# Second cross attention: stacked queries and keys laid by DMA through DRAM instead of by selection matmuls

## The chip, the core and the metric

One core of a Trainium2 chip runs the whole kernel. The metric is device time in microseconds, less is better. The engines are TensorE (PE; its weight loads are listed as PEld), VectorE (DVE), ScalarE (ACT), GpSimd (POOL) and SyncE (SP, whose queue issues most DMAs). TensorE's granted clock has two levels, 2.4 GHz (1.00 in the profile) and 1.2 GHz (0.50).

## What is computed

A block of 8 batches, 256 rows, width 256, with four residual steps: a cross attention, a routed expert layer, a second cross attention and a layer with sign weights. The change is in the third:

```
h = layernorm(x)
q, k, v = h @ Wq + bq, ctx @ Wk + bk, ctx @ Wv + bv         # 16 heads of 16 columns
scores = q k^T / 4 + rel_bias                               # per head, 256 x 256
x = x + tanh(g) * (softmax(scores) v @ Wo + bo)
x = x + tanh(g') * (layernorm(x) @ sign(W)^T)
```

## The kernel before

The four steps run one after the other. The last stage, `xattn1`, holds the second attention and the sign layer. It works in *slots*, one per batch b (0 to 7), and each slot is written out as 16 heads h. At head h TensorE issues the scores of head h + 2, every fourth time the product with the values (L2216), the transpositions of head h's probabilities (`turn_probs`, L2198), and then what the table `USES` puts at this head. VectorE adds the bias and takes the maximum of head h + 1 (L1966), ScalarE makes the exponentials (L2059), and the transposed probabilities are copied to SBUF by ScalarE, or for the heads of `BY_DVE` by VectorE. The scores of the next batch's heads 0 and 1 are issued at heads 14 and 15, so the slots run into each other.

`USES` gives for each piece of other work its name, whether it is for the next batch, its head, one of three PSUM work banks, and the lag in heads after which ScalarE and VectorE empty the bank. `ctx` and `x` are transpositions, `k`, `q`, `v` and `y` projections, `oj0`, `oj1` and `o` belong to the attention's output, `x3` and `ff` to the sign layer of the batch before. All engines follow this written order; nothing is reordered, and each engine waits for semaphores in place.

Products with float32 accuracy are made from two rounded parts: ScalarE rounds to a high part, VectorE subtracts it for the low part. For the scores, each head's 16 columns of queries and keys are needed as 64 stacked rows, made of four blocks of 16: queries as (high, high, low, low), keys as (high, low, high, low). One matmul over 64 rows then gives all four partial products. `stacked` holds eight pairs of heads as [128, 8, 256], double-buffered by batch.

The stacks are laid by *selection matmuls* (L2161): for each pair of heads two matmuls with 0/1 matrices `sel` (set up on GpSimd at the end of the expert stage, L1316 to L1321) lay the parts into a PSUM bank. `k0` to `k3` and `q0` to `q3` are eight such uses of a batch, each with four matmuls, and ScalarE copies each bank into `stacked` (L2048).

On SP, `load` brings a batch's context, `store` writes a batch's result. On GpSimd, `gather` fetches the expert outputs of a batch by indirect DMA and `combine` sums them.

Ahead of slot 0, `IN_FIRST` lists the work on batches 0 and 1 that is done before the first scores.

Of the kernel before, what the change touches and what calls it, by code (L numbers as in the profile page):

```python
# [23 lines left out]
def flamingo_kernel(  # L24
# [26 lines left out]
    scratch_rinv = nc.dram_tensor("scratch_rinv", [2, H0 // 2, S], F32, kind="Internal").ap()  # L51
    scratch_xe = nc.dram_tensor("scratch_xe", [E * CAP, D], F32, kind="Internal").ap()
    scratch_oe = nc.dram_tensor("scratch_oe", [E * CAP, D], F32, kind="Internal").ap()

    with stack as keep:
# [29 lines left out]
        sel = {n: [sb(f"sel{n}_{part}", [P, 4, 2, 4, DK], F32R) for part in ("hi", "lo")] for n in ("q", "k")}  # L85
# [335 lines left out]
def xattn0(nc, keep, env):  # L421
# [23 lines left out]
    with ExitStack() as phase:  # L445
# [88 lines left out]
        x_updated = sem("x_updated")  # L534
# [150 lines left out]
        def _(dve):  # L685
# [43 lines left out]
            def take(name, b):  # L729
# [13 lines left out]
                elif name[0] == "y":  # L743
# [5 lines left out]
                    if t == T - 1:  # L749
                        wait_emptied(dve, "y0", b)  # L750
                        wait_emptied(dve, "y1", b)
                        dve.sem_inc(x_updated, 1)
# [363 lines left out]
def moe(nc, keep, env):  # L1116
# [13 lines left out]
    l1_parts, swT, sel, b_cols, b_neg, bv_row, bo1_g = (env[k] for k in ("l1_parts", "swT", "sel", "b_cols", "b_neg", "bv_row", "bo1_g"))  # L1130
# [15 lines left out]
    with ExitStack() as phase:  # L1146
# [131 lines left out]
        def _(pool):  # L1278
# [34 lines left out]


            blocks = {("q", 0): (0, 1), ("q", 1): (2, 3), ("k", 0): (0, 2), ("k", 1): (1, 3)}
            for n, part in blocks:  # L1316
                nc.gpsimd.memset(sel[n][part][:].bitcast(F32), 0.0).then_inc(w2_hi, 1)
            pool.wait_ge(w2_hi, E + 4)
            for (n, part), at in blocks.items():
                for k in at:  # L1320
                    nc.gpsimd.tensor_copy(sel[n][part][:, :, :, k, :], ident[:].rearrange("p (m h i) -> p m h i", m=4, h=2)).then_inc(w2_hi, 1)  # L1321
# [281 lines left out]
def xattn1(nc, keep, env):  # L1603
# [7 lines left out]
    w2, swT, sel, b_cols, b_neg, bv_row, bo_g = (env[k] for k in ("l1_parts", "swT", "sel", "b_cols", "b_neg", "bv_row", "bo1_g"))  # L1611
# [9 lines left out]
    BY_DVE = (1, 4, 7, 10, 13)  # L1621
    WORK = 3

    with ExitStack() as phase:
# [38 lines left out]
        USES = (("ctx", True, 0, 0, 2), ("oj0", False, 2, 1, 1), ("oj1", False, 3, 2, 1), ("k", True, 3, 0, 2), ("x", True, 4, 1, 2),  # L1663
# [6 lines left out]
                 "weight_copied", "combined", "summed", "x2_ready", "xb_ready", "xn_ready", "scores_ready", "biased", "probs_ready", "turned",  # L1670
                 "pT_act", "pT_dve", "pv_ready", "o_parts_out", "rinv_ready", "v_ready", "own_front_rstd",
                 "own_late_rstd", "x3_ready", "x3n_ready", "fin_ready")
        (own_front, own_late, own_combine, f_moments, f_rstd, l_moments, l_rstd, index_copied, weight_copied, combined, summed,
         x2_ready, xb_ready, xn_ready, scores_ready, biased, probs_ready, turned, pT_act, pT_dve, pv_ready, o_parts_out, rinv_ready,
         v_ready, own_front_rstd, own_late_rstd, x3_ready, x3n_ready, fin_ready) = [sem(n) for n in names]
        ready = {u[0]: sem(f"{u[0]}_in_bank") for u in USES if len(u[0]) != 2 or u[0][0] not in "qk"}
        stack_in_bank = sem("stack_in_bank")
        STACKS = [u[0] for u in USES if u[0] not in ready]
        hi_out = {n: sem(f"{n}_hi_out") for n in ("ctx", "k", "o", "x3", "x", "q")}
        bank_free = [sem(f"bank_free{i}") for i in range(WORK)]  # L1680
        ctx_loaded = env["ctx_loaded"]
# [4 lines left out]
        c_rows = ctx_in.rearrange("b (t p) d -> b p t d", p=P)  # L1686
        out_rows = out.rearrange("b (t p) d -> b p t d", p=P)
# [13 lines left out]
        FIRST = [u[0] for u in USES if u[1] and u[0][0] not in "xq"] + [u[0] for u in USES if u[1] and u[0][0] in "xq"]  # L1701
# [48 lines left out]
        def _(sp):  # L1750
# [7 lines left out]
            for b in (1, 2, 3):  # L1758
                sp.wait_ge(ready["ctx"], b)
                load(b)  # L1760
# [525 lines left out]
```

## Time and profile before

| | us |
|---|---|
| runs of the kernel, median of 3 | 1037.44 (1032.82 to 1040.31) |
| the profiled execution | 1040.8 |
| its span, first to last instruction | 1039.1 |
| TensorE busy in the span | 952.7 (92%) |
| mean granted clock of TensorE | 0.964 |

Times in the profile count from the first instruction. The last stage begins near 700.7 us; its first scores are issued at 737.5, and slot 7 ends with the kernel. A span of a matmul in the list is longer than the time it holds the engine, as matmuls overlap, so costs are read from one start to the next. What an engine waited for stands in brackets where the profile can tell.

### The profile page before, as it was taken

The numbers are of one execution on the slowest core, as the hardware profiler recorded it, in microseconds if no ns is written. First come the engines' busy times: TensorE is split into PE (matmuls) and PEld (weight loads), VectorE is DVE, ScalarE is ACT, GpSimd is POOL, SyncE is SP. The second block draws the span as 40 slices with busy tenths as digits, with TensorE's granted clock in tenths as the row PEclk, the third lists the DMA queues.
The fourth block names the chain that finished last, engine by engine and source line by source line (L and its number), as shares of the span: only waits on it lengthen the run. The fifth ranks groups of instructions, "written<-read, shape, count | busy, mean of one in ns | idle before, by whom it ended". The sixth has DMA issues, their size and how long they took to land. (4 is left out here: it accounts for less than half of the span.)

```text
span 1039.1 us, 20326 instructions
## 1 busy us (share of the span) xinstructions
PE 952.7 (92%) x6614; PEld 750.5 (72%) x6614; DVE 644.1 (62%) x1826; ACT 531.0 (51%) x1013; POOL 344.7 (33%) x372
## 2 busy tenths in 40 slices
PE   1999999999999999778999999986799999999984
PEld 1876777777777755547999999975567777777763
DVE  4445566766666557674555655564458877787763
ACT  3455354444435332013565655632477678777771
POOL 1000103240404030263444444447845643731000
PEclk9999999999999999997999999998689999999997
DMA  7998011212112020275776667623111101100000
GB/s 248 104 231 306 21 42 37 68 51 53 63 40 83 1 83 1 71 277 167 222 206 207 211 211 221 204 79 102 41 52 42 54 29 50 50 20 10 8 3 21
DMA packets 83485, 103.68 MB, mean 100 GB/s; under 512 B 9808, under 2 KB 70768, under 8 KB 83424
## 3 DMA queue, kind: packets, MB, share of 16 engines
q1 hardware_dynamic: 66016, 76.06, 26.0%
q0 software_dynamic: 6144, 16.34, 4.9%
q10 hardware_dynamic: 11264, 10.49, 2.9%
q8 instruction: 35, 0.57, 0.2%
q14 instruction: 26, 0.21, 0.1%
HBM read 67.55 MB, written 35.76 MB: 99 GB/s over the span
## 5 line engine op out<-in xcount | busy, mean ns | idle before, releaser
L2059 ACT ACTIVATE area<-area,c_max_neg 128x256 f32<-128x256 f32 x256 | 116.4, 508 | 29.8 <-DVE c_max_neg L1966 27.9
L917 ACT ACTIVATE a_probs<-a_scores 128x1024 f32<-128x1024 f32 x64 | 65.5, 1024 | 119.7 <-PE a_pv L1064 98.1
L1966 DVE CUSTOM_DVE_ANT_0 area<-c_scores,rel_bias 128x256 f32<-128x256 f32 x256 | 97.2, 419 | 27.9 <-issue 13.3
L2198 PE MATMUL c_turn<-ident,area 128*128 128x128 f32 x512 | 88.1, 297 | 9.6 <-ACT area L2059 7.2
L726 DVE TENSOR_SCALAR a_probs<-a_probs 128x1024 f32<-128x1024 f32 x64 | 44.3, 692 | 82.2 <-ACT a_probs L917 81.3
L2198 PEld LDWEIGHTS c_turn<-ident,area 128*128 128x128 f32 x512 | 56.5, 146 | 38.3 <-issue 21.1
L1551 PE MATMUL m_h<-m_xeT_hi,m_w_hi 128*128 128x320 f32 x256 | 81.3, 317 | 2.7 <-DVE m_xeT_lo L1410 2.7
L1552 PE MATMUL m_h<-m_xeT_lo,m_w_hi 128*128 128x320 f32 x256 | 80.9, 316 | 0.0
L1553 PE MATMUL m_h<-m_xeT_hi,m_w_lo 128*128 128x320 f32 x256 | 80.7, 315 | 0.0
L1287 POOL TENSOR_TENSOR m_w_lo<-m_w,m_w_hi 128x512 fp32r<-128x512 f32 x32 | 41.3, 1291 | 118.5 <-ACT m_w_hi L1443 117.0
L375 POOL DMA_INDIRECT scratch_xe<-area,r_send_index x64 | 68.8, 1074 | 24.2 <-issue 17.3
L1050 PE MATMUL a_scores<-a_qT,a_kT 64*128 64x256 f32 x512 | 72.8, 402 | 0.3 <-ACT a_probs L917 0.3
L1064 PE MATMUL a_pv<-a_probs,a_v 128*64 128x256 f32 x512 | 69.4, 392 | 0.3 <-ACT a_oT L924 0.3
L2189 PE MATMUL c_scores<-c_kS,c_qS 64*128 64x256 f32 x256 | 66.1, 341 | 1.9 <-DVE c_max_neg L1966 1.0
L654 POOL TENSOR_TENSOR a_var_eps<-a_moments,eps 128x4 f32<-128x4 f32 (+1 forms) x16 | 4.6, 285 | 183.7 <-DVE a_moments L698 168.1
L1796 POOL DMA_INDIRECT area<-scratch_oe,c_index_now x56 | 54.1, 966 | 20.8 <-issue 14.9
L1050 PEld LDWEIGHTS a_scores<-a_qT,a_kT 64*128 64x128 f32 x512 | 45.6, 186 | 18.4 <-issue 12.5
L1349 DVE TENSOR_TENSOR m_w_lo<-m_w,m_w_hi 128x512 fp32r<-128x512 f32 x32 | 22.0, 691 | 58.2 <-ACT m_w_hi L1443 58.2
L1551 PE MATMUL m_out<-m_w_hi,m_e_gated_hi 128*128 128x256 f32 (+1 forms) x192 | 56.9, 296 | 0.6 <-DVE m_e_gated_lo L1414 0.6
L1819 POOL TENSOR_TENSOR c_var_eps<-c_moments,eps 128x2 f32<-128x2 f32 x16 | 3.2, 200 | 159.5 <-DVE c_moments L1899 79.8
L2071 ACT COPY c_pT<-c_turn 128x512 f32<-128x512 f32 x88 | 51.5, 585 | 9.0 <-PE c_turn L2198 8.5
L2189 PEld LDWEIGHTS c_scores<-c_kS,c_qS 64*128 64x128 f32 x256 | 39.3, 193 | 22.0 <-issue 7.5
(308 smaller groups left out, 2721.6 us busy)
## 6 DMA issues: line engine op xcount, KB each, us to landing
m_w<-in_L_ffn_w SPq DMA_DIRECT2D x96, 256.0 KB, 3.7
scratch_xe<-area SPq DMA_DIRECT2D x40, 256.0 KB, 3.4
m_xe<-scratch_xe SPq DMA_DIRECT2D x32, 256.0 KB, 2.6
scratch_oe<-m_oe ACTq DMA_DIRECT2D x32, 256.0 KB, 4.2
scratch_rel<-a_oT SPq DMA_DIRECT2D x1, 4088.0 KB
a_spread_own<-scratch_rinv SPq DMA_DIRECT2D x14, 256.0 KB, 4.0
rel_bias<-scratch_rel SPq DMA_DIRECT2D x1, 3072.0 KB, 14.6
x_all<-in_x SPq DMA_DIRECT2D x8, 256.0 KB, 3.2
```

Of the source, the lines that this page charges most:

```text
L375: self.nc.gpsimd.indirect_dma_start(out=scratch_xe, out_offset=bass.IndirectOffsetOnAxis(ap=self.send_index[p][:, t, k:k + 1], axis=0), in ...
L917: nc.scalar.activation(probs[:, g % 2], ps_scores[:, g % 2], ACT.Exp, scale=SC).then_inc(exp_ready, 1)
L1050: ins = nc.tensor.matmul(ps_scores[:, j % 2, h, t, :], qkT["k"][p][rows, j, t * P:(t + 1) * P], qkT["q"][p][rows, j, :], start=True, stop= ...
L1064: ins = nc.tensor.matmul(pair_o[h * D0:(h + 1) * D0, :], v_heads[b % 2][:, t, 2 * j + h, :], probs[:, j % 2, h, t, :], start=(t == 0), sto ...
L1551: nc.tensor.matmul(out, a[0], b[0], start=first, stop=False)
L1552: nc.tensor.matmul(out, a[0], b[1], start=False, stop=False)
L1553: return nc.tensor.matmul(out, a[1], b[0], start=False, stop=last)
L1796: nc.gpsimd.indirect_dma_start(out=rows[:, t, k, :], out_offset=None, in_=scratch_oe, in_offset=bass.IndirectOffsetOnAxis(ap=index_now[:, ...
L1966: nc.vector.tensor_tensor_reduce(s_neg[:, h % 2, t, :], ps_scores[:, h % 2, t, :], rel_bias[:, h, (1 - t) * P:(1 - t) * P + S], 1.0, 3.0e3 ...
L2059: nc.scalar.activation(probs[:, h % 2, t, :], s_neg[:, h % 2, t, :], ACT.Exp, bias=max_neg[:, h % 2, t:t + 1], scale=-1.0).then_inc(probs_ ...
L2189: ins = nc.tensor.matmul(ps_scores[:, h % 2, t, :], stacked["q"][p][at, m, t * P:(t + 1) * P], stacked["k"][p][at, m, :], start=True, stop ...
L2198: ins = nc.tensor.transpose(ps_turn[:, h % 2, tk, tq * P:(tq + 1) * P], probs[:, h % 2, tq, tk * P:(tk + 1) * P], ident[:])
```

## The change

- The selection matmuls, their ScalarE copies, the matrices `sel` and the uses `k0` to `k3` and `q0` to `q3` go.
- SP has a function `stack`: once the low part of a batch's keys or queries is ready, two DMAs write both parts (256 KB each) to DRAM, and when these have landed, eight DMAs read blocks of 16 rows back into 16 partitions each of `stacked`.
- TensorE waits on the count of these reads: at head 14 of a slot for both stacks of the next batch, and before the first scores for three stacks (keys of batches 0 and 1, queries of batch 0). ScalarE waits, before it overwrites a high part, until the one before has been written to DRAM.
- `k` and `x` are emptied one head after instead of two, `q` moves from head 8 to head 6 and to another bank, `v` to another bank; `LATE_AT` moves by one head; `BY_DVE` has four heads instead of five.
- In `IN_FIRST`, batch 0 and 1 have context, keys and values, then batch 0 has rows and queries.
- The semaphore `combined` is merged into `x2_ready`.

```diff
-    BY_DVE = (1, 4, 7, 10, 13)
+    BY_DVE = (0, 5, 8, 12)
...
-        USES = (("ctx", True, 0, 0, 2), ("oj0", False, 2, 1, 1), ("oj1", False, 3, 2, 1), ("k", True, 3, 0, 2), ("x", True, 4, 1, 2),
-                ("o", False, 5, 2, 1), ("k0", True, 6, 0, 2), ("y", False, 7, 1, 1), ("q", True, 8, 2, 2), ("k1", True, 9, 0, 2),
-                ("v", True, 10, 1, 2), ("q0", True, 11, 2, 2), ("q1", True, 12, 0, 2), ("x3", False, 12, 1, 1), ("k2", True, 13, 2, 2),
-                ("ff", False, 14, 0, 1), ("k3", True, 14, 1, 1), ("q2", True, 15, 2, 2), ("q3", True, 15, 1, 2))
+        USES = (("ctx", True, 0, 0, 2), ("oj0", False, 2, 1, 1), ("oj1", False, 3, 2, 1), ("k", True, 3, 0, 1), ("x", True, 4, 1, 1),
+                ("o", False, 5, 2, 1), ("q", True, 6, 0, 1), ("y", False, 7, 1, 1), ("v", True, 10, 2, 2), ("x3", False, 12, 1, 1),
+                ("ff", False, 14, 0, 1))
...
-        LATE_AT = (8, 9, 10)
+        LATE_AT = (9, 10, 11)
...
+            def stack(name, b, p, nth):
+
+                sp.wait_ge(parts_ready, nth + 1)
+                n = "qk".index(name)
+                for part in range(2):
+                    sp.dma_start(scratch_parts[n, p, part].rearrange("(c r) s -> r c s", c=C), qk2[name][part][:].bitcast(F32)).then_inc(parts_saved, 16)
+                sp.wait_ge(parts_saved, 32 * (nth + 1))
+                for h in range(2):
+                    for r in range(4):
+                        rows = scratch_parts[n, p, ORDER[name][r]].rearrange("(m h i) s -> h i m s", h=2, i=DK)[h]
+                        at = 64 * h + DK * r
+                        sp.dma_start(stacked[name][p][at:at + DK, :, :].bitcast(F32), rows).then_inc(stacks_in, 16)
+
+            def slot(b, p, loads, behind):
+
+                if loads:
+                    sp.wait_ge(ready["ctx"], b + 2)
+                    load(b + 2)
+                stack("k", b + 1, 1 - p, 2 * b + 2)
+                stack("q", b + 1, 1 - p, 2 * b + 3)
+                if behind:
+                    store(b - 1, 1 - p)
...
+                    if not isinstance(b, int) or b > 1:
+                        act.wait_ge(parts_saved, 64 * b)
...
-                elif name[0] in "qk":
-                    emptied(name[0])
-                    for k in range(2):
-                        m = 2 * int(name[1]) + k
-                        for part in range(2):
-                            ins = nc.tensor.matmul(bank[:, k * S:(k + 1) * S], sel[name[0]][part][:, m % 4].rearrange("p h k i -> p (h k i)"),
-                                                   qk2[name[0]][part][:, m // 4, :], start=(part == 0), stop=(part == 1))
...
                     elif more:
                         if h + 2 == H:
-                            emptied("q0")
-                            emptied("k0")
+
+                            pe.wait_ge(stacks_in, 256 * (b + 2))
                         scores(b + 1, 1 - p, h + 2 - H)
...
-            stacks_ready()
+
+            pe.wait_ge(stacks_in, 384)
             scores(0, 0, 0)
```

## Rows read from the trace of the kernel before

**Rows 1.** The page, part 1: busy time, share of the span, instructions of each engine.
```profile
PE 952.7 (92%) x6614; PEld 750.5 (72%) x6614; DVE 644.1 (62%) x1826; ACT 531.0 (51%) x1013; POOL 344.7 (33%) x372
```
**Rows 2.** Busy time by stretch, slots 1 and 6: from:to, length, engines, clock, DMA share, GB/s.
```profile
774.30:809.80 35.50, 34.44 (x281) 27.18 (x280) 28.21 (x101) 27.18 (x62) 18.48 (x18) 1.00 0.16 46
...
952.80:988.50 35.70, 34.90 (x288) 27.68 (x290) 26.23 (x102) 27.96 (x64) 3.04 (x5) 1.00 0.02 8
```
**Rows 3.** The page, part 4: the chain that ended last, share of the span by line.
```profile
PE c_turn L2198 5%; PE c_scores L2189 3%; PE c_o L2216 2%; ACT area L2059 2%; PE c_work L2161 2%; DVE area L1966 1%; PE c_work L2116 1%; PE c_work L2117 1%; PE c_work L2118 1%; PE c_work L2181 1%; PE c_work L2123 1%; PE c_work L2170 1%; ACT c_pT L2071 0%; DVE c_pT L1973 0%; ACT c_k_hi L2039 0%
```
**Rows 4.** Timeline of TensorE, slot 4 into 5: start, us, line, operation, tiles, count.
```profile
911.81 0.50 PE L2189 MATMUL c_scores<-c_kS,c_qS 64*128 64x256 f32 x2
...
914.67 0.66 PE L2198 MATMUL c_turn<-ident,area 128*128 128x128 f32 x4
...
916.20 0.50 PE L2189 MATMUL c_scores<-c_kS,c_qS 64*128 64x256 f32 x2
...
919.08 0.66 PE L2198 MATMUL c_turn<-ident,area 128*128 128x128 f32 x4
919.67 0.50 PE L2189 MATMUL c_scores<-c_kS,c_qS 64*128 64x256 f32 x2
...
925.23 0.28 PE L2118 MATMUL c_work<-c_ctxT_hi,l_wk_lo 128*128 128x256 f32 x1
```
**Rows 5.** Sources of L2161 and L2048: durations ns min/median/max, first and last start.
```profile
L2161 PE MATMUL c_work<-c_k_hi,selk_hi x64: 276/283/514, 707.6 to 984.7; 128*128 128x256 f32 x64
...
L2048 ACT CAST c_kS<-c_work x32: 562/586/592, 708.4 to 985.1; 128x512 fp32r<-128x512 f32 x32
```
**Rows 6.** Timelines of VectorE and GpSimd, slot 5: the rows' normalisation beside combine.
```profile
923.63 2.85 DVE L1885 TENSOR_SCALAR area<-area,c_moments,c_rstd 128x256 f32<-128x256 f32 x2
...
923.95 2.38 POOL L1809 TENSOR_TENSOR area<-area 128x1024 f32<-128x1024 f32 x1
```
**Rows 7.** DMA issues: tiles, queue, count, KB each, median us from issue to landing.
```profile
scratch_oe<-m_oe ACTq DMA_DIRECT2D x32, 256.0 KB, 4.2
...
cin<-in_ctx SPq DMA_DIRECT2D x8, 256.0 KB, 2.7
...
out<-area SPq DMA_DIRECT2D x8, 256.0 KB, 2.2
```
**Rows 8.** Timeline of SP: issue of plain loads, and of reads back through DRAM.
```profile
98.06 2.67 SPq L605 DMA_DIRECT2D a_spread_own<-scratch_rinv  x4
...
439.90 0.47 SPq L1247 DMA_DIRECT2D m_wq_rows<-in_L_xattn_Wq  x1
```
**Rows 9.** Stretches: loads of 128 partitions, then L605's of 64; DMA share, GB/s last.
```profile
10.00:12.00 2.00, 0.00 (x0) 0.00 (x0) 1.19 (x7) 0.00 (x0) 0.61 (x2) 1.00 0.99 401
...
145.90:146.90 1.00, 1.00 (x10) 0.98 (x9) 0.00 (x0) 0.81 (x1) 0.00 (x0) 1.00 1.02 223
```
**Rows 10.** Timeline of VectorE ahead of slot 0: the low parts.
```profile
719.42 0.88 DVE L1922 SCALAR_TENSOR_TENSOR c_k_lo<-c_work,b_cols,c_k_hi 128x256 fp32r<-128x256 f32 x2
...
731.93 0.88 DVE L1922 SCALAR_TENSOR_TENSOR c_q_lo<-c_work,b_neg,c_q_hi 128x256 fp32r<-128x256 f32 x2 [3.28 <-ACT c_q_hi L2039]
```
**Rows 11.** Timeline of TensorE: first scores, two heads of slot 0, and its head 14.
```profile
737.47 0.51 PE L2189 MATMUL c_scores<-c_kS,c_qS 64*128 64x256 f32 x4 [0.72 <-ACT c_qS L2048]
...
742.72 0.79 PE L2189 MATMUL c_scores<-c_kS,c_qS 64*128 64x256 f32 x2
...
744.49 0.79 PE L2189 MATMUL c_scores<-c_kS,c_qS 64*128 64x256 f32 x2
...
771.45 0.50 PE L2189 MATMUL c_scores<-c_kS,c_qS 64*128 64x256 f32 x2
```
**Rows 12.** Stretches of slot 0, columns as in rows 2: TensorE's clock is the third last.
```profile
740.00:745.00 5.00, 5.00 (x18) 3.54 (x18) 4.16 (x18) 3.36 (x8) 3.99 (x6) 0.50 0.35 107
...
755.00:760.00 5.00, 5.00 (x22) 4.45 (x22) 2.25 (x9) 2.27 (x5) 3.78 (x5) 0.50 0.26 79
760.00:765.00 5.00, 3.97 (x33) 2.28 (x31) 1.69 (x7) 3.06 (x8) 4.07 (x5) 0.97 0.37 107
```

More of the change, by code:

```diff
@@ L1312, in _ @@
             split_w2(E - 1, 1)
[L1315 to L1321, printed above, removed]
         @block.vector
@@ L1698, in uses_at @@
             return [(u[0], u[1]) for u in USES if u[2] == h and (more if u[1] else behind)]
-        FIRST = [u[0] for u in USES if u[1] and u[0][0] not in "xq"] + [u[0] for u in USES if u[1] and u[0][0] in "xq"]
-        SECOND = [n for n in FIRST if n[0] not in "xq" and n != "k3"]
-        IN_FIRST = [(n, 0) for n in FIRST if n in SECOND or n == "k3"] + [(n, 1) for n in SECOND] + [(n, 0) for n in FIRST if n[0] in "xq"]
-        FIRST_STACKS = [(n, b) for n, b in IN_FIRST + [(n, 1) for n in STACKS if n not in SECOND] if n in STACKS]
+        FIRST = [u[0] for u in USES if u[1] and u[0] not in ("x", "q")] + [u[0] for u in USES if u[1] and u[0] in ("x", "q")]
+        SECOND = [n for n in FIRST if n not in ("x", "q")]
+        IN_FIRST = [(n, b) for b in range(2) for n in SECOND] + [(n, 0) for n in ("x", "q")]
         def empty_banks(take, b, p, h, more, behind):
@@ L1756, in store @@
                 sp.dma_start(out_rows[bass.ds(b, 1)].rearrange("b p t d -> p (b t) d"), x3[p][:]).then_inc(stored[p], 16)
-            for b in (1, 2, 3):
-                sp.wait_ge(ready["ctx"], b)
-                load(b)
-            store(0, 0)
-            with sp.Fori(2, B // 2) as i:
-                for p in range(2):
-                    b = 2 * i + p
-                    sp.wait_ge(ready["ctx"], b)
-                    load(b)
-                    store(b - 3, 1 - p)
-            store(B - 3, 1)
+            def stack(name, b, p, nth):
[17 more added lines that the diff above has]
+                    store(b - 1, 1 - p)
+            sp.wait_ge(ready["ctx"], 1)
+            load(1)
+            stack("k", 0, 0, 0)
+            sp.wait_ge(ready["ctx"], 2)
+            load(2)
+            stack("k", 1, 1, 1)
+            stack("q", 0, 0, 2)
+            stack("q", 1, 1, 3)
+            with sp.Fori(0, B // 2 - 2) as i:
+                slot(2 * i + 1, 1, True, True)
+                slot(2 * i + 2, 0, True, True)
+            slot(B - 3, 1, True, True)
+            slot(B - 2, 0, False, True)
             store(B - 2, 0)
@@ L1907, in take @@
             def take(name, b, p):
-                if name not in STACKS:
+                if True:
                     bank = ps_work[:, BANK[name], :]
@@ L2040, in take @@
                                              scale=1.0).then_inc(hi_out[name], 1)
-                elif name in STACKS:
-                    if isinstance(b, int) and b < 2:
-                        nth = FIRST_STACKS.index((name, b))
-                    else:
-                        nth = len(STACKS) * b + STACKS.index(name)
-                    act.wait_ge(stack_in_bank, nth + 1)
-                    m = 2 * int(name[1])
-                    nc.scalar.copy(stacked[name[0]][p][:, m:m + 2, :].rearrange("p m s -> p (m s)"), bank).then_inc(bank_free[BANK[name]], 1)
             def slot(b, p, more, behind):
@@ L2182, in use @@
                                                        start=(c == 0 and part == 0), stop=(c == C - 1 and part == 1))
-                ins.then_inc(stack_in_bank if name in STACKS else ready[name], 1)
+                ins.then_inc(ready[name], 1)
             def scores(b, p, h):
@@ L2218, in values @@
                 ins.then_inc(pv_ready, 1)
-            def stacks_ready():
-                for k in range(WORK):
-                    pe.wait_ge(bank_free[k], before[k] + used[k])
             def slot(b, p, more, behind):
```

38 lines of the change are left out of this document (22 added, 16 removed).

## The prediction, made before the changed kernel was built

> **What bounds the kernel now.** I read five views: the page, to see which engine carries the span and which operations are large; the stretches, one per batch of the second cross attention, because the page averages four stages; the timeline of TensorE through one batch; the sources of the lines that the change touches; then the DMA issues and the DMA share of short stretches, since the change moves work there. TensorE is busy 92% of the span [rows 1]. In the stage that is changed, each of the six full batch slots (1 to 6) takes 35.7 us, of which TensorE is busy 34.4 to 34.9 at full clock, against 26 to 28 on VectorE and 27 to 28 on ScalarE (the first and the last of the six stand in [rows 2]). The slot of batch 6, where GpSimd has only 3 us of work and no gather runs, is no shorter [rows 2], so TensorE's own length sets the period, not gather or combine. The chain that ended last lists TensorE lines first, with selection matmuls and ScalarE's stack copies in it only here and there [rows 3]. The profiled execution took 1040.8 us (span 1039.1 and 1.7 around it); the median is 1037.4. My sum is made on 1040.8, and 3.4 is taken off at the end.
>
> **What goes.** A batch has 32 selection matmuls. Between a transposition and the next scores lie 1.53 us where eight of them stand (914.67 to 916.20) and 0.59 us where none does (919.08 to 919.67), so one costs 0.94/8 = 0.118 us and a batch 3.8 us [rows 4]. Their spans of 0.28 us overlap [rows 5] and may not be summed. ScalarE loses eight copies of 0.585 us [rows 5] and takes one probability copy more from VectorE; neither engine sets the period, so this is worth nothing by itself. The selectors' memsets and casts on GpSimd lie under the last experts: nothing. If nothing new were waited for, a slot would be 35.7 - 3.8 = 31.9 us.
>
> **What comes.** Each stack (keys or queries of one batch) is, in order on SP: a wait for the low parts, two 256 KB writes to DRAM, a wait until both have landed, and eight reads of 128 KB, each into 16 partitions. TensorE waits at head 14 for both stacks of the next batch before its first scores. Behind that wait stand the batch's last transpositions, ff and all of the next slot, so everybody waits for it.
>
> *Issue.* A plain DMA costs SP about 0.5 us, a read back through DRAM 0.67 [rows 8]: eight reads 4.0 to 5.3 us. This can be no floor above the transfers themselves, if those are slower.
>
> *Write phase.* One 256 KB transfer out lands in 2.2 us from SP and 4.2 from ScalarE's queue [rows 7]; with the second write 0.5 us behind, 2.7 to 4.7 us. I take 3.4.
>
> *Read phase.* No row shows a transfer into 16 partitions. The nearest are L605's, into 64: with the DMA engines busy 1.02 of the time they move 223 GB/s, while loads into all 128 partitions move 401 at 0.99 [rows 9]. So the rate falls with the partitions written although the engines are full. A stack reads 1 MiB (1.049 MB). At 223 GB/s, no further loss, that is 4.7 us: the lower bound. If each further halving of the partitions costs what the first did (223/401 = 0.56), 64 to 16 gives 69 GB/s and 15 us: the upper bound. I take the middle, 10 us (105 GB/s), since the one step that is shown is a large one and nothing shows that it stops at 64.
>
> The Trainium skill (SBUF — State Buffer, section "Door 1: The DMA port swizzle") says that bandwidth follows how many of 16 SBUF ports the partitions reach, measures 104 GB/s for partitions 0 to 15, and that two DMAs on different halves gain only 6% together. By it the reads of a stack take 10.1 us; the trace agrees in direction, with 223 against 401 GB/s.
>
> *The chain per batch.* Take R as the moment when TensorE starts the next batch's first scores (head 14). Before, R = 911.81 and the key product ends at 925.5: 13.7 us, less twelve selection matmuls (1.4) = 12.3 [rows 4]. VectorE gets to the low key part behind its normalisation, which took 2.85 us beside GpSimd's 2.38 us add [rows 6]; key parts then lie complete at about R + 15 (14 without that collision). From there: write phase 3.4; first bytes 1; reads X; the query writes, queued on the same rings behind those reads, 3.0; the query reads X; start and landing 2.0 (a lone 256 KB load lands in 2.7 [rows 7], 0.7 of that data). Sum 9.4 + 2X. The query parts themselves are ready three heads after the keys', 3 x 35.7/16 = 6.7 us, less than the keys' transfers need, so they set nothing. The period R to R is 15 + 9.4 + 2X = 24.4 + 2X. With X = 10 it is 44.4 us: 12.5 above the 31.9 of TensorE's work. The old period is reached at X = 5.65 us.
>
> *The clock.* TensorE then stands still some 12 us in each slot. After the sparse stretch ahead of the first scores it ran at half clock (1.2 GHz) from 740 to 760 us, although busy 5.00 of 5, and rose after the query product [rows 12]. A head took 1.77 us there [rows 11], against 0.43 + 0.59 = 1.02 at full clock [rows 4]. Six heads lie between R and the key product, so a fall costs from nothing (if ff brings the clock back) to about 9 us (heads 4.5, and the products and joins doubled). I take 3: the resumed stretch has the eight dense matmuls of ff in its first head. Period 47.4, or 11.7 more than before, times six: +70.
>
> *Ahead of the slots.* The low parts of batch 1's keys end at 720.3, those of batch 0's queries at 732.8 [rows 10]; the first scores start at 737.47 [rows 11]. After: key reads until 720.3 + 3.4 + 1 + 10 = 734.7, query writes to 737.7, reads to 749.7: +12. If X = 4.7, 732.3 + 3.4 + 2 + 4.7 = 742.4: +5.
>
> *Slot 0.* Only batch 1's queries are laid here. Their product is moved from head 8 to 6, parts at about +21.5 us from the first scores, stack at +21.5 + 3.4 + 2 + 10 = +36.9; before, head 14 came at +34.0 (771.45) [rows 11]: +3.
>
> *Tail.* Saves 1.4, pays for a possible half clock: +2.
>
> Total 12 + 3 + 70 + 2 = +87: 1127.7 on the profiled time, **1124 us** on the median. Costed at nothing: the two shorter lags of the keys and the queries, the extra self-wait of VectorE, and the late steps moved by a head; all lie in TensorE's new idle time, and if that isn't there each costs some 0.1 to 0.5 us a slot. Stores and context loads on SP stand behind the stacks, but their data are needed a slot later.
>
> **Rivals.** (a) *The transfers are hidden, and the kernel gets faster.* The rate doesn't fall below 64 partitions, or reads to different partitions run beside each other: X = 4.7, period 24.4 + 9.4 = 33.8. Six slots give -11, the start +5, slot 0 -1, tail -1.4: 1032 on the profile, 1029 on the median. With the short ends (write 2.7, parts at R + 14) the period nears 31.9, six slots give -23, and it is about 1016. For it: the rings idle today (share 0.16 of a slot at most [rows 2]), and issue needs only 4 us a stack. Against it: [rows 9], and that two stacks are strictly one after the other on one queue. It decides at X under 5.65.
> (b) *The same wait, but smaller*: X of 5.7 to 8, hence periods of 36 to 41 with little loss of clock: 1043 to 1075 on the median.
> (c) *No DMA wait, but the clock falls.* Without the selection groups there is no dense product from ff at head 14 to the keys at head 3, and VectorE's 28 us with its in-order waits comes near 31.9. Losing 0.75 us over five heads gives back 3.75 us, all of the 3.8: 1037 to 1050. Against it: from 916.20 to the key product no dense product stands either, and the slots' clock is 1.00 [rows 2, 4].
>
> **How the numbers follow.** Forecast (X of 8 to 15, periods 42 to 57) 0.60; (b) 0.13; (a) 0.21, of which 0.13 more than 1% faster; (c) 0.06, half of it within 1%. About 1% is what a measurement of this kernel can tell from no change. Faster 0.13, same 0.13, slower 0.74. The forecast's own range runs from 1075 to 1199: X = 8 at full clock gives a period of 40.4, +28 for six slots, +9, +1 and 0, that is 1075; X = 15 gives 57.4, +130, +22 for the start, +8 and +2, or 1199, both ends less likely than their inside. To hold 8 in 10 the range must reach into (a), down to 1028, which leaves about 0.13 below; above 1180 lies some 0.06.
>
> **What would show it.** TensorE's scores at head 14 (L2189's successor) idle 8 to 14 us before them, released by the DMA into the stacked tiles; a slot of 43 to 50 us with TensorE busy about 31 at full clock; the DMA share near 1 with 90 to 130 GB/s while a stack is read, and read DMAs landing later and later after their issue, up to 7 us or more; the clock row under 1.00 after each wait. Wrong if: reads move 220 GB/s or more (then (a)); the head 14 wait is released by SP's issue and not by transfers; the slots are 32 to 34 us.

## The result, and the profile after

The changed kernel takes **1093.83 us** (median of four runs, 1091.03 to 1113.16), the kernel before 1036.38 beside it: a ratio of 1.054, with a 95% interval of 1.051 to 1.058. It is slower by 5.4%. The run at 1113.16 us was in a slower state at a lower clock, and the ratios here leave such runs out. The profiled execution took 1091.03 us, 50.2 more than the profiled one before.

The page, part 1 (busy time by engine), part 4 (the chain that ended last) and the row of part 5 for the scores, against [rows 1, 3]:

```profile
PE 931.8 (86%) x6358; PEld 724.6 (67%) x6358; DVE 651.1 (60%) x1818; ACT 505.8 (46%) x957; POOL 339.2 (31%) x360
...
PE 29%; DMA 11%; DVE 5%; SPq 4%; issue 4%; ACT 2%; POOL 2%; DVEq 0%; ACTq 0%; POOLq 0%
DMA c_qS<-scratch_parts 5%; DMA scratch_parts<-c_q_lo 4%; SPq L1761 4%; PE m_h L1540 3%; PE m_h L1541 3%; PE m_h L1542 3%; PE m_turn L1534 3%; PE c_turn L2208 3%; PE m_out L1540 2%; PE c_scores L2199 2%; PE m_out L1541 2%; PE m_out L1542 2%
...
L2199 PE MATMUL c_scores<-c_kS,c_qS 64*128 64x256 f32 x256 | 70.3, 361 | 62.8 <-DMA c_qS<-scratch_parts 61.1
```

TensorE has 256 instructions and 21 us less to do, and the kernel takes 50 us more. The new lines in the chain are the read of the query stack, the write of the query parts, and SP's line of the reads; the scores alone stand idle 61.1 us for the read.

Timeline of TensorE, the scores that wait for the stacks: the first ones, then those at head 14 of slots 0, 3, 4 and 6 (start, us, line, tiles, idle before and its releaser):

```profile
744.98 0.80 PE L2199 MATMUL c_scores<-c_kS,c_qS 64*128 64x256 f32 x4 [15.06 <-DMA c_qS<-scratch_parts]
780.66 0.79 PE L2199 MATMUL c_scores<-c_kS,c_qS 64*128 64x256 f32 x2 [4.94 <-DMA c_qS<-scratch_parts]
...
913.54 0.79 PE L2199 MATMUL c_scores<-c_kS,c_qS 64*128 64x256 f32 x2 [6.48 <-DMA c_qS<-scratch_parts]
955.41 0.79 PE L2199 MATMUL c_scores<-c_kS,c_qS 64*128 64x256 f32 x2 [6.62 <-DMA c_qS<-scratch_parts]
...
1034.53 0.49 PE L2199 MATMUL c_scores<-c_kS,c_qS 64*128 64x256 f32 x2 [4.61 <-DMA c_qS<-scratch_parts]
```

In the kernel before, the scores of head 14 in slots 0 and 6 are these:

```profile
769.96 0.50 PE L2189 MATMUL c_scores<-c_kS,c_qS 64*128 64x256 f32 x2
...
982.57 0.50 PE L2189 MATMUL c_scores<-c_kS,c_qS 64*128 64x256 f32 x2
```

The row at 771.45 that [rows 11] calls head 14 is head 15: 32 score matmuls of slot 0 come before the one at 769.96, as before the one at 780.66 here, and 34 before 771.45.

These rows give the whole sum. The first scores start 7.5 us later than in [rows 11] (744.98 against 737.47). Slot 0 takes 35.7 us to its head 14, before 32.5: +3.2. From 780.66 to 1034.53 lie six periods, 253.9 us or 42.3 each; before they took 212.6, or 35.4 each: +41.3. What is left after the last one, 54.8 us of the span of 1089.3, was 56.5: -1.8. Together +50.2. The six periods are not alike: 43.3, 46.5, 43.0, 41.9, 41.0 and 38.1 us.

Busy time by stretch, from head 14 to head 14, the periods that begin at 913.54 and at 996.42 (columns as in [rows 2]):

```profile
913.54:955.41 41.87, 33.15 (x248) 25.23 (x249) 29.43 (x99) 24.38 (x54) 18.36 (x18) 0.91 0.55 113
...
996.42:1034.53 38.11, 32.34 (x248) 25.01 (x249) 26.52 (x99) 24.35 (x54) 3.04 (x5) 0.94 0.48 89
```

In the first one TensorE is idle for 8.7 us, and its clock is 0.91 where it was 1.00. Where the 41.87 us go is read from SP's timeline, in the same period:

```profile
931.49 0.36 SPq L1755 DMA_DIRECT2D scratch_parts<-c_k_hi  x1
...
934.30 3.64 SPq L1761 DMA_DIRECT2D c_kS<-scratch_parts  x8
938.05 0.38 SPq L1755 DMA_DIRECT2D scratch_parts<-c_q_hi  x1
...
945.88 3.63 SPq L1761 DMA_DIRECT2D c_qS<-scratch_parts  x8
```

The key parts are ready 17.95 us after the period's start. Their writes take 2.8 us (931.49 to 934.30). From the first key read to the landed query writes it is 11.6 us; SP has the query writes out at 938.5, but they land 7.4 us later. From the first query read to the scores it is 9.5 us. The sum is 41.9. Part 6 of the page shows the same queue (KB each, median us from issue to landing): the same two writes take 2 to 3 us for the keys and over 6 for the queries, which are behind the key reads.

```profile
scratch_parts<-c_k_hi SPq DMA_DIRECT2D x8, 256.0 KB, 2.2
scratch_parts<-c_k_lo SPq DMA_DIRECT2D x8, 256.0 KB, 2.9
scratch_parts<-c_q_hi SPq DMA_DIRECT2D x8, 256.0 KB, 6.3
scratch_parts<-c_q_lo SPq DMA_DIRECT2D x8, 256.0 KB, 6.5
```

A microsecond in which only query reads run (the last two columns are DMA share and GB/s):

```profile
951.00:952.00 1.00, 0.00 (x0) 0.00 (x0) 0.00 (x0) 0.17 (x1) 0.00 (x0) 1.00 1.13 137
```

137 GB/s with the DMA engines full. A stack is 1.049 MB, so it takes 7.6 to 7.7 us (X below).

Behind the key parts' 17.95 us stand these rows of VectorE and GpSimd, which answer to [rows 6]:

```profile
925.65 3.71 DVE L1902 TENSOR_SCALAR area<-area,c_moments,c_rstd 128x256 f32<-128x256 f32 x2
...
930.59 0.87 DVE L1939 SCALAR_TENSOR_TENSOR c_k_lo<-c_work,b_cols,c_k_hi 128x256 fp32r<-128x256 f32 x2
```
```profile
923.15 3.60 POOL L1824 TENSOR_TENSOR area<-area,c_weight_now 128x2048 f32<-128x2048 f32 x1 [0.16 <-POOL c_weight_now L1821]
926.84 2.38 POOL L1826 TENSOR_TENSOR area<-area 128x1024 f32<-128x1024 f32 x1
```

VectorE's two normalising instructions take 3.71 us beside GpSimd's multiplication and add, and end with the latter (929.4 and 929.2); in [rows 6] they took 2.85. The low key parts stand behind them in VectorE's order, and behind passes over scores, a reciprocal and a product. So they did in the kernel before, in the slot of [rows 6]:

```profile
928.87 0.87 DVE L1922 SCALAR_TENSOR_TENSOR c_k_lo<-c_work,b_cols,c_k_hi 128x256 fp32r<-128x256 f32 x2 [0.36 <-ACT c_k_hi L2039]
```

That is, key parts complete at 929.74, 17.9 us after the head 14 at 911.81 [rows 4]. Take off the 1.4 us of the twelve selection matmuls ahead of the key product, and 16.5 is left; e3 below shows 16.4 in a period whose first 16 us run at full clock. The 1.5 us from there to 17.95 go with the half clock after the wait.

### The profile page after: what moved, and what is told of

The parts are those of the page before. It is cut to its first block, busy times and chain, and to the rows that moved or that the text cites. A ratio compares the mean times of both kernels' runs of the same rounds, so it can differ in the third digit from the quotient of the medians.

```text
span 1089.3 us, 19791 instructions
## 1 busy us (share of the span) xinstructions
PE 931.8 (86%) x6358; PEld 724.6 (67%) x6358; DVE 651.1 (60%) x1818; ACT 505.8 (46%) x957; POOL 339.2 (31%) x360
## 4 chain that ended last, share of the span: by engine, by line
PE 29%; DMA 11%; DVE 5%; SPq 4%; issue 4%; ACT 2%; POOL 2%; DVEq 0%; ACTq 0%; POOLq 0%
DMA c_qS<-scratch_parts 5%; DMA scratch_parts<-c_q_lo 4%; SPq L1761 4%; PE m_h L1540 3%; PE m_h L1541 3%; PE m_h L1542 3%; PE m_turn L1534 3%; PE c_turn L2208 3%; PE m_out L1540 2%; PE c_scores L2199 2%; PE m_out L1541 2%; PE m_out L1542 2%; DVE area L1902 2%; DMA scratch_parts<-c_k_lo 1%; PE c_o L2226 1%
## 5 line engine op out<-in xcount | busy, mean ns | idle before, releaser
L1986 DVE CUSTOM_DVE_ANT_0 area<-c_scores,rel_bias 128x256 f32<-128x256 f32 x256 | 97.2, 418 | 80.7 <-PE c_scores L2199 54.8
L2199 PE MATMUL c_scores<-c_kS,c_qS 64*128 64x256 f32 x256 | 70.3, 361 | 62.8 <-DMA c_qS<-scratch_parts 61.1
L2208 PE MATMUL c_turn<-ident,area 128*128 128x128 f32 x512 | 92.4, 308 | 13.3 <-ACT area L2076 7.8
L2199 PEld LDWEIGHTS c_scores<-c_kS,c_qS 64*128 64x128 f32 x256 | 42.3, 209 | 86.0 <-issue 52.8
L2208 PEld LDWEIGHTS c_turn<-ident,area 128*128 128x128 f32 x512 | 59.4, 152 | 43.6 <-issue 20.8
L2088 ACT COPY c_pT<-c_turn 128x512 f32<-128x512 f32 x96 | 55.8, 582 | 60.0 <-PE c_turn L2208 60.0
L1285 POOL TENSOR_TENSOR m_w_lo<-m_w,m_w_hi 128x512 fp32r<-128x512 f32 x32 | 41.3, 1291 | 117.3 <-ACT m_w_hi L1432 115.8
```

What stands on the lines that cost most here:

```text
L1986: nc.vector.tensor_tensor_reduce(s_neg[:, h % 2, t, :], ps_scores[:, h % 2, t, :], rel_bias[:, h, (1 - t) * P:(1 - t) * P + S], 1.0, 3.0e3 ...
L2088: nc.scalar.copy(pT[:, h % SLOTS], ps_turn[:, h % 2]).then_inc(pT_act, 1)
L2199: ins = nc.tensor.matmul(ps_scores[:, h % 2, t, :], stacked["q"][p][at, m, t * P:(t + 1) * P], stacked["k"][p][at, m, :], start=True, stop ...
L2208: ins = nc.tensor.transpose(ps_turn[:, h % 2, tk, tq * P:(tq + 1) * P], probs[:, h % 2, tq, tk * P:(tk + 1) * P], ident[:])
```

## The experiments

The theory P: the reads are slow because each lands in 16 neighbouring partitions, and the queries' reads have nothing before them to hide under. The rivals: the round trip through DRAM itself (writes and their wait), the clock, the queue, and the two constants of the schedule that the change also moves (`BY_DVE`, the heads whose probabilities VectorE copies, and `LATE_AT`, the heads of the late steps). The shorter lags, the moves of `q` and `v` and the new order of `IN_FIRST` were not tried alone.

**e1_step4: the same eight reads into every fourth partition.**

```diff
-  sp.dma_start(stacked[name][p][at:at + DK, :, :].bitcast(F32), rows)...
+  sp.dma_start(stacked[name][p][64 * h + r:64 * h + 64:4, :, :].bitcast(F32), rows)...
```

Both orders of the rows give the same attention scores, as queries and keys are laid alike.

> The eight reads of a stack go to every fourth partition of a half (64h + r, step 4) instead of 16 partitions in a row; number, size and source of the DMAs stay. Theory P (the rate of a stack's reads is set by which partitions they write: X = 7.5 us for 1 MiB in the changed kernel): the reads now reach over 64 partitions like L605's (223 GB/s), X = 4.7, the period falls from 42.3 by 5.6 or more to 34 to 37 us, total 1045 to 1060 us. Theory N (the rate is set by the packets of 1 KB, by their number or by the DRAM side): nothing changes, 1091 to 1094 us.

Measured 1069.7 us, ratio 1.026 (1.021 to 1.032): 24 us less than the changed kernel, nearer to P but short of its 1045 to 1060. The mean period is 39.1 us. While only query reads run, they now move

```profile
899.00:900.00 1.00, 0.00 (x0) 0.00 (x0) 0.46 (x4) 0.51 (x2) 0.00 (x0) 1.00 0.67 212
```

212 GB/s at a share of 0.67, no longer 137 at 1.13. The engines have room; SP is the limit. Its eight reads take 5.04 us to issue in place of 3.63 (0.63 us each with the step, 0.45 without), and 1.049 MB in 5.04 us is 208 GB/s. P had put X at 4.7, so this floor alone is a small part of its miss. More of it is the clock: the period from 858.32 to 901.69 ran at 0.78, with TensorE busy 39.0 of its 43.4 us.

**e2_four_reads: four reads, each into every fourth of all 128 partitions.**

```diff
-                for h in range(2):
-                    for r in range(4):
-  rows = scratch_parts[n, p, ORDER[name][r]].rearrange("(m h i) s -> h i m s", h=2, i=DK)[h]
+                for r in range(4):
+  rows = scratch_parts[n, p, ORDER[name][r]].rearrange("(m i) s -> i m s", i=2 * DK)
-  sp.dma_start(stacked[name][p][at:at + DK, :, :].bitcast(F32), rows)...
+  sp.dma_start(stacked[name][p][r::4, :, :].bitcast(F32), rows)...
```

> Four reads of 32 partitions each (every fourth of all 128) instead of eight of 16 in a row; 1024 packets of 1 KB as before. Theory P: they reach over all 128 partitions, the rate nears the 365 to 401 GB/s of plain loads, X = 2.9, the sum 24.4 + 2X = 30.2 us drops under TensorE's own 31.9 a slot, the wait at head 14 goes and the kernel is faster than the one before: 1015 to 1025 us. Theory N: packets are the same, at most 2 us a slot from fewer issues: 1080 to 1094 us.

Measured 1048.6 us, ratio 1.008 (1.005 to 1.011). The issue falls to 2.56 us a stack and the rate rises again, here in its best microsecond:

```profile
881.00:882.00 1.00, 1.00 (x9) 0.75 (x7) 0.98 (x5) 0.59 (x2) 0.00 (x0) 1.00 0.96 318
```

Over the four microseconds in which a query stack is read it is 212, 318, 239 and 256 GB/s. So 45 of the 57 us that the change lost hang on how the reads are laid over the partitions: 24 on which partitions the same eight reads write (e1), and 21 more on four wide reads, where the number of reads and their issue change too. The Trainium skill (SBUF — State Buffer, section "Door 1: The DMA port swizzle") gives the map: 16 neighbouring partitions reach 4 of 16 ports, 16 at a step of four within a half 8, and 32 at a step of four all 16. The order of the three rates, 137, 212 (held down by the issue) and up to 318 GB/s, goes with it. But P had promised 1015 to 1025. SP's stores lie 35.2 to 35.8 us apart in the first three slots with gathers, though no selection matmul is left: something else holds the slots, and the later experiments look for it.

**e11_alternate: the changed kernel's own reads, in an order that alternates between the halves.**

```diff
-                for h in range(2):
-                    for r in range(4):
+                for r in range(4):
+                    for h in range(2):
```

> The changed kernel with its two loops over the reads swapped: the same eight reads, bytes and issue time, but groups of 16 partitions that follow each other in the queue are now 64 partitions apart (0, 64, 16, 80 and so on), not neighbours. Theory N (a read of 16 partitions has its own slow way and halves don't help each other; the prediction's estimate of 6% for two halves together): q's reads go on at about 137 GB/s, 1090 to 1094. Theory P (neighbouring groups share a way that distant groups don't, so it is the order that costs): the rate while only these reads run rises to 180 to 210 GB/s, as in e1_step4, and the time to 1065 to 1080.

Measured 1099.5 us, ratio 1.055 (1.049 to 1.062). The rate is what it was, so this order of the same reads does not help; the spread within one read does:

```profile
871.00:872.00 1.00, 0.00 (x0) 0.00 (x0) 0.00 (x0) 0.00 (x0) 0.00 (x0) 0.50 1.12 135
```

**e3_no_write: the slots' writes and the wait for them left out.**

```diff
-  for part in range(2):
-      sp.dma_start(scratch_parts[n, p, part]..., qk2[name][part]...).then_inc(parts_saved, 16)
-  sp.wait_ge(parts_saved, 32 * (nth + 1))
+  if isinstance(nth, int) and nth < 4:
+      ...
```

> Leaves out the writes to DRAM (and the wait for them) in the slots, so the stacks read back the parts of batches 0 and 1; reads as in the changed kernel. Theory P: the two write phases (3.4 + 3.0 us) go, the slow reads stay: period about 36 us, total 1050 to 1060. Theory W (the round trip's write receipts are what is waited for, the reads are hidden): the wait goes, slots of 32 to 33 us, 1020 to 1030.

ScalarE's wait for the writes goes with them, and the stacks hold the parts of batches 0 and 1. One run gave 1058.8 us, inside P's band. From the head 14 at 783.96 to the one at 1002.74 lie six periods of 36.5 us on average, 5.8 less than in the changed kernel, and three of the six still end in a wait for the query reads. The key reads begin 19.8 us before the scores (801.41 to 821.22). Two stacks at 137 GB/s are 15.3 us of this, with 4.5 left for the gap between them, start and landing. So the writes and the wait for them cost 5.8 us a period, and two stacks of reads 2.6 times that.

**e4_filler: twenty matmuls ahead of the wait at head 14**, into a free bank, to keep TensorE's clock up.

```diff
                         if h + 2 == H:
+                            pe.wait_ge(bank_free[0], before[0] + used[0])
+                            for _ in range(20):
+                                nc.tensor.matmul(ps_work[:, 0, :], ...)
                             pe.wait_ge(stacks_in, 256 * (b + 2))
```

> Twenty idle-time matmuls (128x512, results unused) stand ahead of the wait at head 14, about 4.5 us at full clock, less than most of the waits. If the half clock after the wait costs 3 us a slot, as the sum had it, up to 15 us come back: 1075 to 1085. If the key parts' time is set by VectorE and not by TensorE's clock, nothing changes: 1089 to 1095.

One run gave 1092.0 us. The clock stayed up in the last three periods, of which these are two:

```profile
918.30:959.55 41.25, 36.95 (x268) 28.39 (x269) 29.93 (x99) 24.49 (x54) 18.33 (x18) 0.96 0.54 114
959.55:999.06 39.51, 35.52 (x268) 27.03 (x269) 29.98 (x99) 24.54 (x54) 10.44 (x9) 1.00 0.50 93
```

and yet they are only 0.6 and 1.5 us shorter than the changed kernel's (41.87 and 41.01), and the last one is 1.9 shorter (36.2). In the first one ff still ran at half clock, and the key parts are ready 17.6 us after its start; there VectorE's normalisation takes 4.21 us. In the two periods ahead of these the clock fell in spite of the filler, to 0.79, and they are 1.4 and 3.2 us longer than without it. So the total of this run says little. Its last three periods say that the fall of the clock costs 1 to 2 us of the 42: it isn't what keeps the kernel slow.

**e5_split_reads: e2, with each stack read in two stages.** Heads 0 to 3 (256 KB a stack) are read first, the others after both first stages; TensorE waits for the first stage at head 14 and for the rest inside the batch, ahead of its fifth head.

```diff
+            def rings(name, p, a, z, done):
+                ... rows = ...[:, a:z, :]
+                sp.dma_start(stacked[name][p][r::4, a:z, :].bitcast(F32), rows).then_inc(done, 16)
...
                 stack("k", b + 1, 1 - p, 2 * b + 2)
                 stack("q", b + 1, 1 - p, 2 * b + 3)
+                rings("k", 1 - p, 2, 8, stacks_rest)
+                rings("q", 1 - p, 2, 8, stacks_rest)
...
+                        if h == 2:
+                            pe.wait_ge(stacks_rest, 240 if isinstance(b, int) and b == 0 else 128 * (b + 1) + 48)
...
-                            pe.wait_ge(stacks_in, 256 * (b + 2))
+                            pe.wait_ge(stacks_in, 128 * (b + 2))
```

> As e2_four_reads (four reads of 32 partitions a stack), but each ring is read in two stages: pairs of heads 0 and 1 first (256 KB a stack), the other six (768 KB) after q's first stage; TensorE waits at head 14 for the first stage only, and at head 2 of the batch itself, ahead of its fifth head's scores, for the rest. Theory Q (what is left of the loss is the queue: in e2_four_reads q's writes took 6.0 us behind k's 1 MB of reads, and q's reads 4.1 us past the issue): waits of the scores for DMAs in the six slots fall from 0 to 3 us to none, the first scores come at 738 to 741 in place of 743.9; 1030 to 1040 us, 8 to 17 less than e2's 1048.6 median. Theory V (VectorE and the pace of the engines that hand work to each other set e2's slots of 35.5 us, the DMA only the start): slots stay 35 to 36, 1041 to 1048.

Measured **1031.0 us**, ratio 0.993 (0.991 to 0.996): 0.7% faster than the kernel before, and inside Q's band. (The expectation counts pairs of heads: "0 and 1" are heads 0 to 3.) The timeline has one wait of scores for a DMA left, the first:

```profile
741.45 0.80 PE L2208 MATMUL c_scores<-c_kS,c_qS 64*128 64x256 f32 x4 [10.09 <-DMA c_qS<-scratch_parts]
```

Its slots, and VectorE's normalising lines from 740 to 985 us (in the columns of part 5):

```profile
845.00:880.00 35.00, 31.18 (x253) 23.63 (x252) 30.49 (x102) 24.37 (x55) 18.34 (x18) 1.00 0.44 135
...
948.00:980.00 32.00, 30.45 (x249) 23.40 (x250) 26.35 (x99) 24.09 (x55) 3.04 (x5) 1.00 0.33 107
```
```profile
L1911 DVE TENSOR_SCALAR area<-area,c_moments,c_rstd 128x256 f32<-128x256 f32 x14 | 27.0, 1966 | 0.0
...
L1930 DVE TENSOR_SCALAR c_x3n<-area,c_moments,c_rstd 128x256 f32<-128x256 f32 x12 | 10.1, 883 | 2.7 <-POOL c_rstd L1847 2.7
```

SP's stores of a batch lie 34.2 to 34.7 us apart, and 32.0 in the one slot where GpSimd has only 3 us of work. That last one is the 31.9 us that the prediction worked out for a slot in which nothing new is waited for. In the others VectorE is busy for some 30 us: its two instructions of each kind take 1966 and 883 ns, where the kernel before had 1163 and 408 over the same stretch, that is 2.6 us a slot more. In the 32 us slot VectorE has 26.4, and there the first pair takes 0.73 us in all, against 4.3 to 4.5 in the four slots before it. In each of those four TensorE waits about 1 us for that pair:

```profile
821.52 0.66 PE L2149 MATMUL c_work<-ident,area 128*128 128x128 f32 x4 [1.00 <-DVE area L1911]
```

So with the DMA out of the way, VectorE beside GpSimd is next. The slots with gathers take 34.4 us on average and not 32.0, so it would hold back 2.4 of the 3.8 us that TensorE gave up; that the one causes the other is read from these rows and was not tried by itself.

**e9_k_rings: one part of the change alone**, on the kernel before: k's stack by the change's writes and eight reads, with SP's stores behind them, q's by its matmuls.

```diff
-  ("k0", True, 6, 0, 2), ... ("k1", True, 9, 0, 2), ... ("k2", ...), ... ("k3", ...)
-                            emptied("k0")
+                            pe.wait_ge(stacks_in, 128 * (b + 2) + 48)
```

> One part of the change alone, on the kernel before with its schedule constants: only k's stack goes through DRAM, with the change's own eight reads of 16 partitions; q keeps its selection matmuls and copies. Theory P (the change loses by q's reads alone, which have no lead; k's have 12 us of it): no scores wait for a DMA, TensorE's busy time falls by the half of 3.8 us a slot, 1.9, and the slots from 35.7 to 33.8 to 34.5; seven times that is 8 to 13 us: 1026 to 1032, faster than before. Theory C (the reads beside the gathers, or a clock that falls, cost by themselves): 1036 to 1050, no gain.

Measured 1039.0 us, ratio 1.001 (0.999 to 1.004). Half of P holds: no scores wait for a DMA in any slot, even with the slow reads, and TensorE's work falls by 2 us a slot:

```profile
881.00:916.00 35.00, 32.62 (x265) 25.26 (x264) 27.80 (x97) 24.97 (x57) 18.38 (x18) 1.00 0.40 90
```

The other half does not: SP's stores still lie 35.2 to 36.9 us apart, against 35.7 to 35.8 before. TensorE's saved time became idle time. The time lies in the band of theory C, but the clock is 1.00 in five of the six slots and 0.95 in one, so a falling clock is not the reason. Here the normalising instructions kept 1246 and 406 ns, so it isn't the wait of e5; TensorE's longest sum of waits is its transpositions' for ScalarE's exponentials, in this view from 740 to 985 us (total, times, longest), where the kernel before had 5.4 us in 10:

```profile
PE c_turn L2225 <- ACT area L2086: 11.6, 21, 0.9
```

Which link of that loop holds the slot stays open.

**e7_before_new_turns: the kernel before with the change's two constants** (which probability copies VectorE makes, and the late steps one head later).

```diff
-    BY_DVE = (1, 4, 7, 10, 13)
+    BY_DVE = (0, 5, 8, 12)
-        LATE_AT = (8, 9, 10)
+        LATE_AT = (9, 10, 11)
```

> The kernel before, selection matmuls and all, with only the two constants of the schedule as in the change. It is the part of the change that holds no DMA. Theory N (TensorE paces these slots at 35 us busy of 36): 1036 to 1042, no difference. Theory V (VectorE's longer instructions reach the path): 1044 to 1055.

Measured 1050.5 us, ratio 1.011 (1.007 to 1.014): V's band. Alone, the constants cost the kernel before 1%; its stores lie 37.1 to 37.4 us apart. They also lengthen the normalising instructions, from 1163 and 408 ns to 1353 and 890.

**e6_old_turns and e8_split_old_turns: the reverse edit**, the old constants in e2 and in e5.

> As e2_four_reads with the two constants of the schedule as before the change: VectorE copies the turned probabilities of heads 1, 4, 7, 10 and 13 again, not of 0, 5, 8 and 12, and the late steps stand at heads 8 to 10. In e2 VectorE's normalizing instruction took 1872 ns on average and the second one 884, before the change 1257 and 408, both beside GpSimd's gathers. Theory V (these constants put VectorE beside GpSimd, and that paces the slots): both fall back to about 1250 and 410, slots of 35.5 become 34 to 35, 1038 to 1045. Theory N (they are neutral): within 3 us of e2's 1048.6. Third possibility: the fifth copy on VectorE costs more than it gives, 1052 to 1058.

> e5_split_reads and e6_old_turns together. If both the queue and VectorE beside GpSimd cost, their gains add: 1020 to 1032, faster than before by over 1%. If only one does, the time of the better of the two. If the slots are paced by neither, 1041 to 1048.

e6 measured 1057.2 us (1.020, 1.015 to 1.026), e8 1054.6 (1.015, 1.010 to 1.020). For e6 this is the third possibility; for e8, 23.6 us above e5, no theory had it. The normalising instructions did not fall back (1734 and 884 ns in e6). So the constants are enough to lengthen them in the kernel before (e7), but taking them back does not shorten them here: in e2 and e5 something else holds them long too. In e8 a slot shows what the old copies do. VectorE's copy of head 7 (one of its old five, none of the change's four), then TensorE's values that wait for it at head 9, then the stretches (TensorE's clock is the third last column):

```profile
878.25 0.67 DVE L2002 COPY c_pT<-c_turn 128x512 f32<-128x512 f32 x1
```
```profile
878.98 1.07 PE L2235 MATMUL c_o<-c_pT,c_v_cols 128*32 128x256 f32 x16 [1.78 <-DVE c_pT L2002]
```
```profile
878.00:879.00 1.00, 0.02 (x3) 0.02 (x3) 1.00 (x4) 0.06 (x1) 0.80 (x1) 1.00 0.80 288
...
881.00:882.00 1.00, 0.87 (x4) 0.58 (x5) 1.00 (x1) 1.00 (x4) 1.00 (x1) 0.50 0.35 115
...
893.00:894.00 1.00, 1.00 (x5) 0.52 (x3) 0.55 (x1) 0.57 (x2) 0.00 (x0) 0.50 0.00 0
```

TensorE stands for 1.8 us in front of the copy, its clock then falls to half (1.2 GHz), and stays there until 894, although TensorE was busy nearly all through. Earlier in the slot scores waited 2.8 us for VectorE's maximum, and 3 us at half clock followed. From 852 to 896 us TensorE is busy 38.2 us with 248 matmuls, where e5 needs 31.2 for 253: the two stretches at half clock cost 7 us on top of the waits.

```profile
856.46 0.79 PE L2208 MATMUL c_scores<-c_kS,c_qS 64*128 64x256 f32 x2 [2.79 <-DVE c_max_neg L1995]
...
967.36 1.07 PE L2235 MATMUL c_o<-c_pT,c_v_cols 128*32 128x256 f32 x16 [1.78 <-DVE c_pT L2002]
```

The fall does not follow each time. TensorE waits for this copy in all six slots, for 1.5 or 1.8 us. Half clock followed four times, for 3 to 13 us, and twice it did not, once behind the 1.78 us at 967.36. In the slots of e5 and e12 no wait of TensorE from 776 to 980 us is longer than 1.2 us, and the clock is 1.00 in all of them.

**e12_split_old_late: e5 with the old late steps only**, the copies as in the change.

> e5_split_reads with the late steps at heads 8 to 10 as before the change, VectorE's copies left at heads 0, 5, 8 and 12. It tells which constant made e8_split_old_turns 23 us slower than e5. Theory L (the late steps): 1048 to 1058, as e8. Theory T (which heads' copies VectorE makes; TensorE's head values wait for the copy of head 7 or 13): 1028 to 1036, as e5.

Measured **1029.2 us**, ratio 0.992 (0.990 to 0.995), the best of all. It differs from e8 by the copies alone, so of the two constants it is the choice of VectorE's copies that made e8 slow (T); where the late steps stand is worth nothing that can be told from none.

**e10_three_copies: e5 with three copies on VectorE**, at heads 1, 6 and 11.

> As e5_split_reads, with three of the sixteen copies of turned probabilities on VectorE (heads 1, 6 and 11) in place of four. Theory V (VectorE, busy 30 of 34 us a slot there with ScalarE at 24, sets the pace): each slot gains up to the 0.68 us of a copy, 1022 to 1028. Theory N (the order of the work, not VectorE's sum, sets it): 1028 to 1040, either side of e5's 1031.0.

Measured 1032.1 us, ratio 0.994 (0.992 to 0.997), as e5: N. A shorter sum on VectorE is not enough here. The edit also moves the copies to other heads, so it doesn't separate their number from their places.

## Why the prediction was right or wrong

It forecast 1124 us with its likeliest case reaching from 1075 to 1199, slower at 0.74. The time is 1093.8: slower, by the mechanism forecast, and 30 us less than the number.

- **The place and the mechanism** were right. Scores at head 14 wait for the DMA into the stacked queries; all six periods grow; the key and query stacks run one after the other. The waits are 4.6 to 9.9 us, where 8 to 14 were forecast.
- **The read phase was mis-sized.** It is the term that carries the miss. "I take the middle, 10 us (105 GB/s)" was a middle between a bound from 64 partitions and the same loss taken twice more; the runs show 137 GB/s and X = 7.6. In 24.4 + 2X the difference is 4.8 us a period or 29 us over six, of the 37 by which the sum on the profiled executions missed (87 forecast, 50.2 measured). The Trainium skill's 104 GB/s for partitions 0 to 15 (SBUF — State Buffer, section "Door 1: The DMA port swizzle"), by which the reads take 10.1 us, is for one such group. By its port map successive reads of the changed kernel go to different ports, and so do those of e11; 137 and 135 GB/s are a third above its 104, and the measurement decides. What lets the queue of reads move more than that is not shown. The 6% for two DMAs on different halves stands in the same page of the Trainium skill, section "Can I just issue two DMAs to hit both halves?"; e11 agrees in that its order, which alternates the halves, moves no more than the other.
- **Luck.** X = 7.6 lies outside the likeliest case (8 to 15) and inside rival (b), whose X of 5.7 to 8 was to give 1043 to 1075 us. For it 24.4 + 2X gives 39.6 us. That the periods came to 42.3, and the time into the range of the likeliest case, is due to 3 us more that came from two places, and the prediction had them in one.
- **The key parts and the clock.** They stood at 15 us and at 3 us a period, 18 together, and the key parts came at 17.95. Two errors cancel in this. The 15 is too early: it stops at VectorE's normalisation, and the kernel before has key parts at 17.9, or 16.5 without the selection matmuls. The clock fell after each wait (0.83 to 0.94 by period), but in the later periods it costs 1.5 to 1.9 us, not 3: 17.95 against 16.4 in e3, and 38.1 against 36.2 for the last period of e4.
- **The other terms of the chain**, in the period from 913.54: write phase 2.8 (3.4 forecast); first key read to landed query writes 11.6 (14); query reads to scores 9.5 (12).
- **Ahead of the slots**: 744.98 against 749.7 forecast, +7.5 in place of +12. 3.1 us of this is that the key reads were nearly through when the query writes went out (at 731.73, landed by 734.56), 1.6 the faster read.
- **Slot 0**: +3.2, as forecast (+3), but by two wrong times: head 14 came at +32.5 before, not +34.0, and at +35.7 after, not +36.9. **Tail**: -1.8, not +2.
- **What bounds the kernel before.** The slot without gathers was read as no shorter. From head 14 to head 14 it is 35.1 us (947.51 to 982.57), and the four before it are 35.7 to 35.8: something in the slots with gathers costs 0.6 us there already.
- **Costed at nothing**: no run tries the lags and the self-wait alone, but TensorE waits 4.6 us or more at each head 14 of the changed kernel, so small delays ahead of it can hide; for the late steps e12 against e5 bears the nothing out. The choice of VectorE's copies was costed at nothing too, and it is worth 25 us once the DMA waits are gone (e8 against e12), and with the late steps 1% in the kernel before (e7).
- **Rivals.** (a) worked out 1029 us for transfers that are hidden; e5, which hides them, gave 1031.0, but not for the reason that the rival gave: its period of 33.8 us was 2X and 24.4 with X = 4.7, and in e5 no slot waits for the DMA. (c) had no DMA wait, and a falling clock or VectorE's order in its place: it did not come in the changed kernel; e5 shows waits for VectorE at full clock, and e8 shows the clock.

## What to carry to other kernels

A transfer that replaces matmuls has to be costed as a chain, from the last operand's readiness to the first use, and the rate of its last link depends on how many partitions a single DMA writes and how far apart they lie: here the same bytes moved at 137, 212 or up to 318 GB/s. Ask what the first consumer really needs, and fetch that first: a quarter of the stack ahead of the rest turned a loss of 0.8% into a gain of 0.7%. And time taken off the engine that bounds is worth only what the next engine's in-order queue lets through: TensorE's 3.8 us a slot gave 1.4 in e5's slots with gathers, and nothing clear in e9, where 1.9 were taken off. A path that the sum needs is read to its end in the trace of before: the key parts' time stood there, 3 us later than the estimate.

## What was not expected of the hardware

- A step of four in the destination's partitions costs SP time: 0.63 us an issue against 0.45 for neighbouring ones, for reads of 16 partitions.
- After a wait of only 1.8 us, TensorE ran at half clock for 13 us, from 882 on with its busy share at 1.00 (e8, 881 to 894); after another of 1.8 us, at 967.36, it did not. In e1 a wait of 3.6 us was followed by half clock for 9 us (902 to 911).
- VectorE's normalising pair takes 0.72 to 0.73 us in the slot without gathers (before, the changed kernel, e5). In the slots with them it took 2.8 to 3.0 us before, 2.7 to 4.4 in the changed kernel and 3.4 to 4.5 in e5, and in each of these 15 cases (five slots of each kernel, slot 0 left out) it ended 0.14 to 0.16 us after an add of GpSimd.
